# Both gate halves first, and their rank-16 products in two row groups, in the last stage of a four-layer decoder kernel

## The chip, the cores and the metric

The kernel runs on one core of a Trainium2 chip. The metric is the device time of one execution in microseconds, as the median of several runs.

## The reference

A decoder of four layers works on x of 8 x 128 tokens with 256 features. The change touches only the last block of the last layer, whose core is this (u is the normalised x, 1024 hidden features, rank R = 16):

```python
h1 = _rmsnorm(u, ln1_w)
attn = _attention(h1, Wq, Wk, Wv, Wo)          # 16 heads of 16, causal softmax
h2 = _rmsnorm(u, ln2_w)
mod = 0.1 * tanh(attn @ A)                     # 16 values per token
gate = h2 @ W_in_base.T + ((h2 @ A) * mod) @ B # rank-16 addition to the gate
out = (silu(gate) * (h2 @ W_up_base.T)) @ W_down.T
```

## The kernel before

The program is one long kernel with hand-written queues for TensorE (PE), VectorE (DVE), ScalarE (ACT), GpSimd (POOL) and the DMA queue. The last stage goes through eight units of 128 tokens in nine passes; pass i does the attention of unit i and the feed-forward part of unit i - 1. The 1024 hidden features are taken in two halves of 512. One PSUM bank takes the gates of a half, with the rank-16 products (`L3f_adapt`) added into it, and another takes its ups; both halves use the same two banks in turn. ScalarE makes SiLU of the gates, VectorE multiplies by the ups, and TensorE does the down products. Each queue is executed in its written order, so what a queue waits for also holds up what stands behind it.

Of the kernel before, what the change touches and what calls it, by code (L numbers as in the profile page):

```python
# [8 lines left out]
ACT = mybir.ActivationFunctionType  # L9
ALU = mybir.AluOpType  # L10
# [98 lines left out]
def build_program(nc, dram, out_d):  # L109
# [81 lines left out]
    w_A_d = dram['w_A_d']  # L191
    w_B_d = dram['w_B_d']
# [6 lines left out]
    with stack:  # L199
        sbuf = stack.enter_context(nc.sbuf_tensor('sbuf', [128, 53100], F32))  # L200
# [427 lines left out]

        w_qkv3 = view(sbuf, 20424, [2, 768])
        w_o3f = view(sbuf, 21960, [2, 256])  # L630
        w_A = view(sbuf, 22472, [2, 16])
        w_B = view(sbuf, 22504, [1024])
        w_in3 = view(sbuf, 23528, [2, 1024])
        w_up3 = view(sbuf, 25576, [2, 1024])
# [8 lines left out]
        L3f_hT = [view(sbuf, 36088 + 256 * a, [2, 128]) for a in range(3)]  # L643
        L3f_qT = view(sbuf, 36856, [2, 128])
        L3f_aoT = view(sbuf, 37112, [2, 128])
        L3f_woa = view(sbuf, 37368, [2, 16])
        L3f_md = view(sbuf, 37400, [128])
        L3f_t = view(sbuf, 37528, [128])
        L3f_g = [view(sbuf, 37656 + 512 * a, [512]) for a in range(2)]
# [9 lines left out]
        L3f_st = view(sbuf, 40332, [8, 12])  # L659
        L3f_S = view(psum, 2048, [4, 2, 2, 128])  # L660
        L3f_S8 = [view(psum, 2048 + 1024 * a, [8, 128]) for a in range(2)]
        L3f_gate = view(psum, 1536, [512])
        L3f_up = view(psum, 0, [512])
        L3f_front = view(psum, 1024, [512])
        L3f_mod = view(psum, 512, [128])
        L3f_low = view(psum, 640, [128])
        L3f_oT = view(psum, 768, [2, 128])
        L3f_woap = view(psum, 2560, [2, 16])

        L3x_unT = [view(sbuf, 40500 + 256 * p, [2, 128]) for p in range(2)]  # L670
        L3x_qm = [view(sbuf, 41012 + 256 * p, [256]) for p in range(2)]
# [207 lines left out]
        def _(sp):  # L879
# [165 lines left out]
            sp.wait_ge(resid_done, L2f_start['resid'] + 8)  # L1045
            sp.dma_start(w_qkv3[:, :, :], w_qkv3_d).then_inc(L3f_w_loaded, 16)
            sp.dma_start(w_o3f[:, :, :], w_o3f_d).then_inc(L3f_w_loaded, 16)
            sp.dma_start(w_A[:, :, :], w_A_d).then_inc(L3f_w_loaded, 16)
            sp.dma_start(w_B[0:16, :], w_B_d).then_inc(L3f_w_loaded, 16)
            sp.dma_start(w_in3[:, :, :], w_in3_d).then_inc(L3f_w_loaded, 16)  # L1050
            sp.dma_start(w_up3[:, :, :], w_up3_d).then_inc(L3f_w_loaded, 16)
            sp.dma_start(w_dn3[:, :, :], w_dn3_d).then_inc(L3f_w_loaded, 16)
# [386 lines left out]
        def _(act):  # L1439
# [767 lines left out]
            def L3f_exp(n, a):  # L2207
                act.wait_ge(sub_done, L3f_start['sub'] + 2 * n + a + 1)
                act.activation(L3f_P[a][:, :, :], L3f_P[a][:, :, :], ACT.Exp, scale=0.25).then_inc(exp_done, 1)
# [11 lines left out]
            def L3f_tanh(n):  # L2221
                act.wait_ge(mod_done, L3f_start['mod'] + n + 1)
                if n > 0:
                    act.wait_ge(t_done, L3f_start['t'] + n)
                act.activation(L3f_md[0:16, :], L3f_mod[0:16, :], ACT.Tanh).then_inc(tanh_done, 1)

            def L3f_silu(n, h):
                act.wait_ge(gate_done, L3f_start['gate'] + 2 * n + h + 1)
                if n > 0:
                    act.wait_ge(prod_done, L3f_start['prod'] + 2 * n + h - 1)  # L2230
                act.activation(L3f_g[h][:, :], L3f_gate[:, :], ACT.Silu).then_inc(silu_done, 1)

            act.wait_ge(L3f_w_loaded, 144)
            for i in range(9):
                if i == 6:
                    L3f_unT(0)
# [32 lines left out]
            for i in range(1, 9):  # L2269
                if i > 0:  # L2270
                    L3f_aoTc(i - 1)
                if i < 7:
                    L3f_unT(i + 1)
                if i > 0:
                    L3f_tanh(i - 1)
                    L3f_silu(i - 1, 0)
                if i < 8:
                    L3f_exp(i, 0)
                    L3f_exp(i, 1)
                if i < 7:  # L2280
                    L3f_qTc(i + 1)
                    L3f_vc(i + 1)
                if i > 0:
                    L3f_silu(i - 1, 1)
                if i < 8:
                    L3f_pTc(i, 0)
                    L3f_pTc(i, 1)
        @block.vector
        def _(dve):
# [1052 lines left out]
            def L3f_lowrank(n):  # L3342
                dve.wait_ge(tanh_done, n + 1)
                dve.wait_ge(low_done, L3f_start['low'] + n + 1)
                if n > 0:
                    dve.wait_ge(gate_done, L3f_start['gate'] + 2 * n)
                dve.scalar_tensor_tensor(L3f_t[0:16, :], L3f_md[0:16, :], 0.1, L3f_low[0:16, :], ALU.mult, ALU.mult).then_inc(t_done, 1)

            def L3f_product(n, h):
                dve.wait_ge(silu_done, L3f_start['silu'] + 2 * n + h + 1)  # L3350
                dve.wait_ge(up_done, L3f_start['up'] + 2 * n + h + 1)
                if n > 0:
                    dve.wait_ge(proj_done, L3f_start['proj'] + n)
                dve.tensor_tensor(L3f_m[:, h, :, :], L3f_up[:, :].rearrange('p (j s) -> p j s', j=4), L3f_g[h][:, :].rearrange('p (j s) -> p j s', j=4), ALU.mult).then_inc(prod_done, 1)

            def L3f_resid(n):
                dve.wait_ge(proj_done, L3f_start['proj'] + n + 1)
# [42 lines left out]
            for i in range(1, 9):  # L3400
                if i < 8:
                    L3f_max(i, 0)
                    L3f_sub(i, 0)
                if i > 0:
                    L3f_lowrank(i - 1)
                if i < 8:
                    L3f_max(i, 1)
                    L3f_sub(i, 1)
                if i > 0:
                    L3f_product(i - 1, 0)  # L3410
                if i < 8:
                    L3f_sums(i, 0)
                    L3f_sums(i, 1)
                if i < 7:
                    L3f_keys(i + 1)
                if i < 6:
                    L3f_hidden(i + 2)
                if i > 0:
                    L3f_product(i - 1, 1)
                    L3f_resid(i - 1)  # L3420
        @block.tensor
        def _(pe):
# [1095 lines left out]
            def L3f_modulate(n):  # L4518
                pe.wait_ge(cat_done, L3f_start['cat'] + n + 1)
                for c in range(2):  # L4520
                    last = pe.matmul(L3f_mod[0:16, :], L3f_woa[:, c, :], L3f_aoT[:, c, :], start=c == 0, stop=c == 1)
                last.then_inc(mod_done, 1)

            def L3f_lowT(n):
                pe.wait_ge(unT_done, L3f_start['unT'] + n + 1)
                if n == 0:
                    pe.wait_ge(resid_done, L3x_start['resid'] + 8)
                for c in range(2):
                    last = pe.matmul(L3f_low[0:16, :], w_A[:, c, :], L3f_hT[n % 3][:, c, :], start=c == 0, stop=c == 1)
                last.then_inc(low_done, 1)  # L4530

            def L3f_gates(n, h):
                if 2 * n + h > 0:
                    pe.wait_ge(silu_done, L3f_start['silu'] + 2 * n + h)
                for j in range(4):
                    for c in range(2):
                        pe.matmul(L3f_gate[:, 128 * j:128 * j + 128], w_in3[:, c, 512 * h + 128 * j:512 * h + 128 * j + 128], L3f_hT[n % 3][:, c, :], start=j == 0 and c == 0, stop=False)

            def L3f_ups(n, h):
                if 2 * n + h > 0:  # L4540
                    pe.wait_ge(prod_done, L3f_start['prod'] + 2 * n + h)
                for j in range(4):
                    for c in range(2):
                        last = pe.matmul(L3f_up[:, 128 * j:128 * j + 128], w_up3[:, c, 512 * h + 128 * j:512 * h + 128 * j + 128], L3f_hT[n % 3][:, c, :], start=c == 0, stop=c == 1)
                last.then_inc(up_done, 1)

            def L3f_adapt(n, h):
                pe.wait_ge(t_done, L3f_start['t'] + n + 1)
                for j in range(4):
                    last = pe.matmul(L3f_gate[:, 128 * j:128 * j + 128], w_B[0:16, 512 * h + 128 * j:512 * h + 128 * j + 128], L3f_t[0:16, :], start=False, stop=j == 3)  # L4550
                last.then_inc(gate_done, 1)

            def L3f_downs(n, h):
                pe.wait_ge(prod_done, L3f_start['prod'] + 2 * n + h + 1)
# [7 lines left out]
            for i in range(9):  # L4562
# [20 lines left out]
                    pe.wait_ge(L3x_unT_done, 8)  # L4583
                    L3f_uTr(0)
                if i == 6:
                    pe.wait_ge(L3f_w_loaded, 144)
                    L3f_qk(0)
            for i in range(9):
                if 0 < i < 8:
                    L3f_scores(i)  # L4590
                if i < 7:
                    L3f_uTr(i + 1)
                if i > 0:
                    L3f_modulate(i - 1)
                    L3f_gates(i - 1, 0)
                    L3f_ups(i - 1, 0)
                    L3f_adapt(i - 1, 0)
                if i < 8:
                    L3f_lowT(i)
                if i < 7:  # L4600
                    L3f_qk(i + 1)
                if i > 0:
                    L3f_gates(i - 1, 1)
                if i > 0:
                    L3f_ups(i - 1, 1)
                if i < 7:
                    L3f_value(i + 1)
                if i > 0:
                    L3f_adapt(i - 1, 1)
                    L3f_downs(i - 1, 0)  # L4610
                if i < 8:
                    L3f_pTr(i, 0)
                    L3f_pTr(i, 1)
                if i > 0:
                    L3f_downs(i - 1, 1)
                if i < 8:
                    L3f_pv(i)
# [139 lines left out]
```

## Time and profile before

| what | before |
|---|---|
| median of 3 runs | 2075.97 us (2075.38 to 2077.4) |
| the profiled execution's own time | 2066.57 us |
| its span in the trace | 2064.8 us |
| TensorE busy, whole span | 1811.5 us (88%) |
| VectorE busy, whole span | 1445.0 us (70%) |
| ScalarE busy, whole span | 1072.5 us (52%) |
| TensorE busy in the last 22.8 us | 18.90 us |

Compare the span with the time of the profiled execution, not with the median: the runs without a profile are counted a little longer. A busy share is an average over many stages; for one stage, read its own window. In a chain of waits, each row is what held up the end at that time. In a timeline each row is an instruction, or some alike in a row, with its start and its duration.

### The profile page before, as it was taken

The numbers are of one execution on the slowest core, as the hardware profiler recorded it, in microseconds if no ns is written. First come the engines' busy times: TensorE is split into PE (matmuls) and PEld (weight loads), VectorE is DVE, ScalarE is ACT, GpSimd is POOL, SyncE is SP. The second block draws the span as 40 slices with busy tenths as digits, with TensorE's granted clock in tenths as the row PEclk, the third lists the DMA queues.
The fourth block names the chain that finished last, engine by engine and source line by source line (L and its number), as shares of the span: only waits on it lengthen the run. The fifth ranks groups of instructions, "written<-read, shape, count | busy, mean of one in ns | idle before, by whom it ended". The sixth has DMA issues, their size and how long they took to land.

```text
span 2064.8 us, 29635 instructions
## 1 busy us (share of the span) xinstructions
PE 1811.5 (88%) x10694; PEld 1294.8 (63%) x10694; DVE 1445.0 (70%) x2364; ACT 1072.5 (52%) x2283; POOL 1125.0 (54%) x828
## 2 busy tenths in 40 slices
PE   7777779799999996899999999868888878998999
PEld 5111148555565674677777777767777665667887
DVE  5788952457553485777777776589999987867563
ACT  4444431344322165666666666557667556755443
POOL 3699950112495174755455545499999952223221
PEclk9788999789999999999999999989999999999999
DMA  4211001141200010110000001000000002000000
GB/s 161 54 36 36 0 1 41 39 184 42 95 29 0 0 30 24 43 33 1 1 1 1 1 1 41 21 1 1 1 1 1 27 1 84 1 1 1 6 9 9
DMA packets 20394, 54.78 MB, mean 27 GB/s; under 512 B 8095, under 2 KB 11848, under 8 KB 17944
## 3 DMA queue, kind: packets, MB, share of 16 engines
q1 hardware_dynamic: 20248, 52.88, 7.7%
q8 instruction: 86, 1.41, 0.3%
q14 instruction: 60, 0.49, 0.1%
HBM read 44.48 MB, written 1.05 MB: 22 GB/s over the span
## 4 chain that ended last, share of the span: by engine, by line
PE 55%; DVE 19%; POOL 10%; issue 8%; ACT 7%; SPq 1%; DMA 0%; DVEq 0%; POOLq 0%; ACTq 0%
POOL sbuf L1344 4%; PE psum L4085 4%; DVE sbuf L2361 4%; PE psum L4148 3%; PE psum L3916 3%; PE psum L3899 2%; PE psum L3891 2%; PE psum L4250 2%; PE psum L3544 2%; POOL sbuf L1352 1%; PE psum L4558 1%; PE psum L4117 1%; PE psum L4133 1%; DVE psum L3134 1%; PE psum L4089 1%
## 5 line engine op out<-in xcount | busy, mean ns | idle before, releaser
L1344 POOL TENSOR_TENSOR sbuf<-sbuf 128x1035 f32<-128x1035 f32 x128 | 248.2, 1967 | 0.9 <-ACT sbuf L1985 0.9
L4250 PE MATMUL psum<-sbuf 128*128 128x128 f32 (+1 forms) x1024 | 144.8, 291 | 60.9 <-ACT sbuf L2017 45.4
L2017 ACT ACTIVATE sbuf<-sbuf 128x1001 f32<-128x1001 f32 (+1 forms) x128 | 141.8, 1138 | 101.4 <-DVE sbuf L3142 69.1
L4250 PEld LDWEIGHTS psum<-sbuf 128*128 128x128 f32 (+1 forms) x1024 | 126.3, 153 | 82.3 <-ACT sbuf L2017 63.7
L1299 POOL TENSOR_TENSOR sbuf<-sbuf 128x512 f32<-128x512 f32 x64 | 66.7, 1042 | 185.0 <-DVE sbuf L3007 185.0
L1125 POOL TENSOR_TENSOR sbuf<-sbuf 128x1024 f32<-128x1024 f32 x64 | 150.0, 2355 | 17.0 <-DVE sbuf L2361 16.0
L2361 DVE TENSOR_TENSOR_SCAN sbuf<-psum,sbuf 128x1024 f32<-128x1024 f32 x64 | 144.6, 2278 | 14.3 <-POOL sbuf L1125 7.5
L1926 ACT ACTIVATE sbuf<-psum,sbuf 128x128 f32<-128x128 f32 x256 | 90.4, 365 | 107.3 <-DVE sbuf L3001 107.3
L3490 PE MATMUL psum<-sbuf 96*128 96x512 bf16 x256 | 83.7, 437 | 63.4 <-DVE sbuf L2361 35.4
L1490 ACT ACTIVATE psum<-psum,sbuf 128x1016 f32<-128x1016 f32 x64 | 68.9, 1081 | 122.4 <-PE psum L3490 122.4
L3134 DVE SCALAR_TENSOR_TENSOR psum<-sbuf,psum 128x1024 f32<-128x1024 f32 (+1 forms) x96 | 122.3, 1274 | 12.3 <-PE psum L4240 5.3
L4085 PE MATMUL psum<-sbuf 128*128 128x512 f32 x256 | 122.1, 600 | 3.5 <-POOL sbuf L1295 3.5
L3142 DVE TENSOR_TENSOR sbuf<-psum,sbuf 128x1024 f32<-128x1024 f32 (+1 forms) x96 | 116.4, 1212 | 3.3
L4148 PE MATMUL psum<-sbuf 128*128 128x256 bf16 x768 | 94.6, 273 | 14.4 <-POOL sbuf L1307 14.2
L3490 PEld LDWEIGHTS psum<-sbuf 96*128 96x128 bf16 x256 | 18.7, 103 | 141.3 <-DVE sbuf L2361 67.1
L1305 POOL TENSOR_TENSOR sbuf<-sbuf 128x512 f32<-128x512 bf16 x64 | 74.5, 1163 | 49.7 <-DVE sbuf L3020 48.1
L4148 PEld LDWEIGHTS psum<-sbuf 128*128 128x128 bf16 x768 | 71.3, 98 | 39.9 <-POOL sbuf L1307 30.6
L1418 POOL TENSOR_TENSOR sbuf<-sbuf 128x1024 f32<-128x1024 f32 x16 | 30.8, 1944 | 120.1 <-DVE sbuf L3340 120.1
L2996 DVE TENSOR_TENSOR sbuf<-psum,sbuf 128x512 f32<-128x512 f32 x64 | 44.3, 692 | 57.1 <-ACT sbuf L1910 57.1
L1307 POOL TENSOR_TENSOR sbuf<-sbuf 128x512 bf16<-128x512 f32 x64 | 81.1, 1268 | 5.0
L1352 POOL TENSOR_TENSOR sbuf<-sbuf 128x1024 f32<-128x1024 f32 (+1 forms) x32 | 68.9, 2153 | 20.9 <-DVE sbuf L3134 20.9
L3523 PE MATMUL psum<-sbuf 128*32 128x512 f32 x256 | 76.8, 730 | 3.9 <-POOL sbuf L1125 3.8
(681 smaller groups left out, 4953.2 us busy)
## 6 DMA issues: line engine op xcount, KB each, us to landing
sbuf<-sbuf SPq DMA_DIRECT2D x50, 128.0 KB, 2.4
sbuf<-w_gu_d SPq DMA_DIRECT2D x2, 2048.0 KB, 11.5
sbuf<-w_p_d SPq DMA_DIRECT2D x8, 512.0 KB, 3.8
sbuf<-w_qkv_d SPq DMA_DIRECT2D x3, 768.0 KB, 4.5
sbuf<-w_e_d SPq DMA_DIRECT2D x1, 2048.0 KB, 7.9
sbuf<-w_dn_d SPq DMA_DIRECT2D x1, 2048.0 KB, 18.1
sbuf<-w_q_d SPq DMA_DIRECT2D x1, 2048.0 KB, 7.9
sbuf<-w_qx_d SPq DMA_DIRECT2D x1, 2048.0 KB, 12.4
```

The lines of the kernel that those rows point to most:

```text
L1125: pool.tensor_tensor(L0a_hc[i % 4][:, :], L0a_hs[i % 2][:, :], L0a_Cr[g % 4][:, :], ALU.mult).then_inc(hc_done, 1)
L1344: pool.tensor_tensor(P_r[g % 7][:, :, :], rows.unsqueeze(2).to_broadcast([128, 23, 45]), cols.unsqueeze(1).to_broadcast([128, 23, 45]), AL ...
L1352: pool.tensor_tensor(Q_r[g % 6][:, 0:w], M_r[L2f_pool_items(g) % 2][:, 0:w], Pf_r[g % 7][:, o:o + w], ALU.mult).then_inc(poolprod_done, 1)
L1926: last = act.activation(prob[:, h, :], L2x_s[:, h, :], ACT.Exp, bias=smax[:, h:h + 1], accum_out=esum[:, h:h + 1])
L2017: act.activation(Q_r[g % 6][:, 0:w], Q_r[g % 6][:, 0:w], ACT.Silu, scale=q8_p[n % 2][:, h:h + 1]).then_inc(silu_done, 1)
L2361: dve.tensor_tensor_scan(L0a_hs[i % 2][:, :], L0a_dAf[i % 2][:, :], L0a_us[i % 3][:, :], 0.0, ALU.mult, ALU.add).then_inc(scan_done, 1)
L3134: dve.scalar_tensor_tensor(M[:, 0:w], Pf_r[g % 7][:, o:o + w], t8_p[n % 2][:, h, 7:8], zps[:, 0:w], ALU.is_ge, ALU.mult).then_inc(mask_don ...
L3142: dve.tensor_tensor(Q_r[g % 6][:, 0:w], Mps[:, 0:w], Pf_r[g % 7][:, o:o + w], ALU.mult).then_inc(prod_done, 1)
L3490: last = pe.matmul(out[:, 512 * h:512 * h + 512], rows, L0a_stack[g % 4][0:96, a, 512 * h:512 * h + 512], start=True, stop=True)
L4085: last = pe.matmul(L2x_q[:, :, :], xs[:, vq, c, :], wq[:, c, 512 * g:512 * g + 512], start=c == 0, stop=c == 1)
L4148: last = pe.matmul(L2x_out[:, :], cat16[:, h, :], w_p3[p][:, 4 * (i % 8) + h, :], start=i % 8 == 0 and h == 0 and p == 0, stop=i % 8 == 7 ...
L4250: last = pe.matmul(Gps[0:m, c, :], Q_r[g % 6][:, 128 * c:128 * c + m], ident[:, :], start=h == 0 and c % 4 == 0, stop=h == 7, skip_group_c ...
```

## The change

The gates of both halves get a PSUM bank each and are done one after the other. The rank-16 products of both halves follow in one function, half 0 from partitions 0 to 15 and half 1 from partitions 32 to 47, by turns; for this the small weights are loaded in copies and the low-rank tiles have 48 rows. The ups of a half go into the bank of its gates, so they wait for its SiLU. On ScalarE both SiLUs stand behind both exponentials; on VectorE the first product stands behind the sums and the keys; on TensorE the first downs stand behind the transposes of the probabilities.

```diff
+        L3f_half = [view(psum, (1536, 0)[h], [512]) for h in range(2)]
...
-            sp.dma_start(w_A[:, :, :], w_A_d).then_inc(L3f_w_loaded, 16)
-            sp.dma_start(w_B[0:16, :], w_B_d).then_inc(L3f_w_loaded, 16)
+            for copy in range(3):
+                sp.dma_start(w_A[:, :, 16 * copy:16 * copy + 16], w_A_d).then_inc(L3f_w_loaded, 16)
+            for h in range(2):
+                sp.dma_start(w_B[32 * h:32 * h + 16, :], w_B_d).then_inc(L3f_w_loaded, 16)
...
@@ ScalarE, pass i
                 if i > 0:
                     L3f_tanh(i - 1)
-                    L3f_silu(i - 1, 0)
                 if i < 8:
                     L3f_exp(i, 0)
                     L3f_exp(i, 1)
+                if i > 0:
+                    L3f_silu(i - 1, 0)
+                    L3f_silu(i - 1, 1)
                 if i < 7:
                     L3f_qTc(i + 1)
                     L3f_vc(i + 1)
-                if i > 0:
-                    L3f_silu(i - 1, 1)
...
@@ VectorE, pass i
-                if i > 0:
-                    L3f_product(i - 1, 0)
-                if i < 8:
                     L3f_sums(i, 0)
                     L3f_sums(i, 1)
                 if i < 7:
                     L3f_keys(i + 1)
+                if i > 0:
+                    L3f_product(i - 1, 0)
...
@@ TensorE
+            def L3f_adapt(n):
+                pe.wait_ge(t_done, L3f_start['t'] + n + 1)
+                for j in range(4):
+                    for h in range(2):
+                        last = pe.matmul(L3f_half[h][:, 128 * j:128 * j + 128], w_B[32 * h:32 * h + 16, 512 * h + 128 * j:512 * h + 128 * j + 128], L3f_t[32 * h:32 * h + 16, :], start=False, stop=j == 3)
+                last.then_inc(gate_done, 1)
 
             def L3f_ups(n, h):
-                if 2 * n + h > 0:
-                    pe.wait_ge(prod_done, L3f_start['prod'] + 2 * n + h)
+                pe.wait_ge(silu_done, L3f_start['silu'] + 2 * n + h + 1)
...
@@ TensorE, pass i
                 if i > 0:
                     L3f_modulate(i - 1)
                     L3f_gates(i - 1, 0)
-                    L3f_ups(i - 1, 0)
-                    L3f_adapt(i - 1, 0)
+                    L3f_gates(i - 1, 1)
+                    L3f_adapt(i - 1)
                 if i < 8:
                     L3f_lowT(i)
                 if i < 7:
                     L3f_qk(i + 1)
                 if i > 0:
-                    L3f_gates(i - 1, 1)
-                if i > 0:
+                    L3f_ups(i - 1, 0)
                     L3f_ups(i - 1, 1)
                 if i < 7:
                     L3f_value(i + 1)
-                if i > 0:
-                    L3f_adapt(i - 1, 1)
-                    L3f_downs(i - 1, 0)
                 if i < 8:
                     L3f_pTr(i, 0)
                     L3f_pTr(i, 1)
                 if i > 0:
+                    L3f_downs(i - 1, 0)
                     L3f_downs(i - 1, 1)
```

## Rows read from the trace of the kernel before

**Rows 1.** Busy time by window (window: length, PE, PEld, DVE, ACT, POOL, clock, DMA).

```profile
1976.00:1998.00 22.00, 21.65 (x192) 18.75 (x192) 12.76 (x16) 10.06 (x17) 5.92 (x5) 1.00 0.02 8
```

**Rows 2.** Chain of waits, last stage (start us, us, what): scores, rank-16 products, ups.

```profile
1984.14 1.07 PE psum L4498 x16
...
1989.89 1.10 PE psum L4550 x8
...
2037.32 2.05 PE psum L4544 x16
```

**Rows 3.** Timeline of VectorE and ScalarE, one unit: subtraction, exponentials, SiLU's load, SiLU.

```profile
1991.63 1.22 DVE L3330 TENSOR_TENSOR sbuf<-sbuf 128x1024 f32<-128x1024 f32 x1
...
1992.92 2.00 ACT L2209 ACTIVATE sbuf<-sbuf 128x1024 f32<-128x1024 f32 x2
...
1999.05 1.28 ACT L2231 ACT_TABLE_LOAD   x1
2000.34 0.60 ACT L2231 ACTIVATE sbuf<-psum 128x512 f32<-128x512 f32 x1
```

More of the change, by code:

```diff
@@ L630, in build_program @@
         w_o3f = view(sbuf, 21960, [2, 256])
-        w_A = view(sbuf, 22472, [2, 16])
+        w_A = view(sbuf, 29680, [2, 48])
         w_B = view(sbuf, 22504, [1024])
@@ L645, in build_program @@
         L3f_aoT = view(sbuf, 37112, [2, 128])
-        L3f_woa = view(sbuf, 37368, [2, 16])
+        L3f_woa = view(sbuf, 29776, [2, 48])
         L3f_md = view(sbuf, 37400, [128])
@@ L661, in build_program @@
         L3f_S8 = [view(psum, 2048 + 1024 * a, [8, 128]) for a in range(2)]
-        L3f_gate = view(psum, 1536, [512])
-        L3f_up = view(psum, 0, [512])
+        L3f_half = [view(psum, (1536, 0)[h], [512]) for h in range(2)]
         L3f_front = view(psum, 1024, [512])
@@ L667, in build_program @@
         L3f_oT = view(psum, 768, [2, 128])
-        L3f_woap = view(psum, 2560, [2, 16])
+        L3f_woap = view(psum, 2560, [2, 48])
         L3x_unT = [view(sbuf, 40500 + 256 * p, [2, 128]) for p in range(2)]
@@ L2224, in L3f_tanh @@
                     act.wait_ge(t_done, L3f_start['t'] + n)
-                act.activation(L3f_md[0:16, :], L3f_mod[0:16, :], ACT.Tanh).then_inc(tanh_done, 1)
+                act.activation(L3f_md[0:48, :], L3f_mod[0:48, :], ACT.Tanh).then_inc(tanh_done, 1)
             def L3f_silu(n, h):
-                act.wait_ge(gate_done, L3f_start['gate'] + 2 * n + h + 1)
+                act.wait_ge(gate_done, L3f_start['gate'] + n + 1)
                 if n > 0:
                     act.wait_ge(prod_done, L3f_start['prod'] + 2 * n + h - 1)
-                act.activation(L3f_g[h][:, :], L3f_gate[:, :], ACT.Silu).then_inc(silu_done, 1)
-            act.wait_ge(L3f_w_loaded, 144)
+                act.activation(L3f_g[h][:, :], L3f_half[h][:, :], ACT.Silu).then_inc(silu_done, 1)
+            act.wait_ge(L3f_w_loaded, 192)
             for i in range(9):
@@ L3345, in L3f_lowrank @@
                 if n > 0:
-                    dve.wait_ge(gate_done, L3f_start['gate'] + 2 * n)
-                dve.scalar_tensor_tensor(L3f_t[0:16, :], L3f_md[0:16, :], 0.1, L3f_low[0:16, :], ALU.mult, ALU.mult).then_inc(t_done, 1)
+                    dve.wait_ge(gate_done, L3f_start['gate'] + n)
+                dve.scalar_tensor_tensor(L3f_t[0:48, :], L3f_md[0:48, :], 0.1, L3f_low[0:48, :], ALU.mult, ALU.mult).then_inc(t_done, 1)
             def L3f_product(n, h):
@@ L3353, in L3f_product @@
                     dve.wait_ge(proj_done, L3f_start['proj'] + n)
-                dve.tensor_tensor(L3f_m[:, h, :, :], L3f_up[:, :].rearrange('p (j s) -> p j s', j=4), L3f_g[h][:, :].rearrange('p (j s) -> p j s', j=4), ALU.mult).then_inc(prod_done, 1)
+                dve.tensor_tensor(L3f_m[:, h, :, :], L3f_half[h][:, :].rearrange('p (j s) -> p j s', j=4), L3f_g[h][:, :].rearrange('p (j s) -> p j s', j=4), ALU.mult).then_inc(prod_done, 1)
             def L3f_resid(n):
@@ L4520, in L3f_modulate @@
                 for c in range(2):
-                    last = pe.matmul(L3f_mod[0:16, :], L3f_woa[:, c, :], L3f_aoT[:, c, :], start=c == 0, stop=c == 1)
+                    last = pe.matmul(L3f_mod[0:48, :], L3f_woa[:, c, :], L3f_aoT[:, c, :], start=c == 0, stop=c == 1)
                 last.then_inc(mod_done, 1)
@@ L4528, in L3f_lowT @@
                 for c in range(2):
-                    last = pe.matmul(L3f_low[0:16, :], w_A[:, c, :], L3f_hT[n % 3][:, c, :], start=c == 0, stop=c == 1)
+                    last = pe.matmul(L3f_low[0:48, :], w_A[:, c, :], L3f_hT[n % 3][:, c, :], start=c == 0, stop=c == 1)
                 last.then_inc(low_done, 1)
             def L3f_gates(n, h):
-                if 2 * n + h > 0:
-                    pe.wait_ge(silu_done, L3f_start['silu'] + 2 * n + h)
+                if n > 0:
+                    pe.wait_ge(prod_done, L3f_start['prod'] + 2 * n + h - 1)
@@ L4535, in L3f_gates @@
                 for j in range(4):
                     for c in range(2):
-                        pe.matmul(L3f_gate[:, 128 * j:128 * j + 128], w_in3[:, c, 512 * h + 128 * j:512 * h + 128 * j + 128], L3f_hT[n % 3][:, c, :], start=j == 0 and c == 0, stop=False)
+                        pe.matmul(L3f_half[h][:, 128 * j:128 * j + 128], w_in3[:, c, 512 * h + 128 * j:512 * h + 128 * j + 128], L3f_hT[n % 3][:, c, :], start=j == 0 and c == 0, stop=False)
+            def L3f_adapt(n):
[4 more added lines that the diff above has]
+                last.then_inc(gate_done, 1)
@@ L4539, in L3f_ups @@
             def L3f_ups(n, h):
-                if 2 * n + h > 0:
-                    pe.wait_ge(prod_done, L3f_start['prod'] + 2 * n + h)
+                pe.wait_ge(silu_done, L3f_start['silu'] + 2 * n + h + 1)
                 for j in range(4):
                     for c in range(2):
-                        last = pe.matmul(L3f_up[:, 128 * j:128 * j + 128], w_up3[:, c, 512 * h + 128 * j:512 * h + 128 * j + 128], L3f_hT[n % 3][:, c, :], start=c == 0, stop=c == 1)
+                        last = pe.matmul(L3f_half[h][:, 128 * j:128 * j + 128], w_up3[:, c, 512 * h + 128 * j:512 * h + 128 * j + 128], L3f_hT[n % 3][:, c, :], start=c == 0, stop=c == 1)
@@ L4545, in L3f_ups @@
                 last.then_inc(up_done, 1)
[L4547 to L4551, printed above, removed]
             def L3f_downs(n, h):
@@ L4585, in _ @@
                 if i == 6:
-                    pe.wait_ge(L3f_w_loaded, 144)
+                    pe.wait_ge(L3f_w_loaded, 192)
                     L3f_qk(0)
```

## The prediction

> The change acts in the last stage. There TensorE sets the pace: in a steady 22 us window it is busy for 21.65 us [rows 1], and one unit of 128 tokens takes about 21.9 us.
>
> What it removes: the two rank-16 groups of four products cost 1.10 us each [rows 2]. In two row groups by turns I expect the eight to take about 1.0 us, because the scores, eight products of 256 columns in four row groups, take 1.07 us [rows 2]. That is 1.1 us less work per unit, and 0.2 to 0.3 us of present idle time can go too.
>
> What it adds: the ups now wait for SiLU, and on ScalarE SiLU stands behind both exponentials. The scores end at 1985.21 [rows 2] and the second subtraction at 1992.85 [rows 3], 7.64 us later. Then follow the second exponential (1.0), SiLU's table load (1.28) and SiLU (0.60) [rows 3]: the first ups can start 10.6 to 10.7 us after the scores. By then TensorE has little to do. The first rank-16 product began 4.68 us after the scores [rows 2] and does so again, with gates in place of ups; with 1.0 for the pairs, 0.5 for the low-rank input and 1.8 for the next queries and keys it is out of work at 8.0. It idles 2.6 us, and each of six passes grows by about 1.1 us.
>
> In the seventh pass no next unit fills the wait. Before, its second ups began 8.25 us after the scores, at 2037.32 [rows 2]; now both ups start at 10.7, about 3 us lost. The ending, without exponentials, gains 1.3 us. Sum: 6 x 1.1 + 3.0 - 1.3 = +8.3 us.
>
> The strongest way to a faster kernel: if SiLU needed no reload behind the exponentials, the ups would start 1.28 us earlier in seven passes, and the kernel would take 2075 us.
>
> I predict 2084 us, range 2080 to 2088; faster by over 0.2% 0.04, within 0.2% 0.10, slower 0.86.

## The result, and the profile after

The changed kernel is slower by about twice what was forecast.

| what | before | changed |
|---|---|---|
| median of 22 runs each | 2073.51 us | 2087.91 us |
| ratio, 95% interval | | 1.0072 (1.0054 to 1.0089) |
| the profiled execution's own time | 2066.57 us | 2075.78 us |
| its span | 2064.8 us | 2074.1 us |
| start of the scores of the first full pass | 1896.43 us | 1890.91 us |
| from there to the end of the span | 168.4 us | 183.2 us |

The spans differ by 9.3 us, the last stage by 14.8 us. The code ahead of the stage does not have the same length in each execution: over the seven traces read here, the scores of the first full pass start between 1890.9 and 1907.1 us. So the stage is compared from its own start, and whole times only over several runs. An execution's time is 1.7 to 1.9 us longer than the span of its own trace; what else lies between a trace and a median is the spread of the executions (2058.1 to 2081.5 us for the kernel before), and a profiled one can lie above the median too (2075.66 us beside 2067.44 in an experiment below). One execution of a later experiment, 2231 us at a mean granted clock of 0.82, was in a slower state and stands in no ratio.

The busy times of the changed kernel in two windows of 23 us (columns as in [rows 1]), which answer to the window of before there:

```profile
1979.00:2002.00 23.00, 20.65 (x181) 18.28 (x180) 11.87 (x14) 10.09 (x17) 5.45 (x4) 0.93 0.02 7
2002.00:2025.00 23.00, 20.65 (x195) 18.29 (x194) 13.14 (x17) 10.09 (x17) 5.70 (x4) 1.00 0.02 7
```

TensorE had 0.35 us without work in 22 us; now it has 2.35 us in 23 us. And the granted clock of TensorE (a share of 2.4 GHz), 1.00 in the window of before, is 0.93 in one window and 1.00 in the other. The timeline of the changed kernel (start, duration, engine, line; in brackets the idle time before it and what ended it) shows one pass with the queues that lead to the ups, the ups of all seven full passes, and the rows that bound the first six passes and the seventh. Line numbers have moved: L4543 is now the rank-16 products and L4550 the ups.

```profile
1890.91 1.15 PE L4498 MATMUL psum<-sbuf 32*128 32x256 f32 x16
...
1902.76 5.41 PE L4550 MATMUL psum<-sbuf 128*128 128x128 f32 x32 [2.35 <-ACT sbuf L2232]
...
1927.02 3.84 PE L4550 MATMUL psum<-sbuf 128*128 128x128 f32 x32 [2.35 <-ACT sbuf L2232]
...
1949.71 5.47 PE L4550 MATMUL psum<-sbuf 128*128 128x128 f32 x32 [2.35 <-ACT sbuf L2232]
...
1974.02 5.47 PE L4550 MATMUL psum<-sbuf 128*128 128x128 f32 x32 [2.35 <-ACT sbuf L2232]
...
1986.50 1.15 PE L4498 MATMUL psum<-sbuf 32*128 32x256 f32 x16
...
1992.28 1.16 PE L4543 MATMUL psum<-sbuf 16*128 16x128 f32 x16
...
1993.93 2.05 PE L4482 MATMUL psum<-sbuf 128*128 128x128 f32 x16
1994.06 1.23 DVE L3331 TENSOR_TENSOR sbuf<-sbuf 128x1024 f32<-128x1024 f32 x1
1995.32 1.06 ACT L2210 ACTIVATE sbuf<-sbuf 128x1024 f32<-128x1024 f32 x1 [2.78 <-DVE sbuf L3331]
1996.40 1.28 ACT L2232 ACT_TABLE_LOAD   x1
1997.69 1.09 ACT L2232 ACTIVATE sbuf<-psum 128x512 f32<-128x512 f32 x2
...
1998.34 5.41 PE L4550 MATMUL psum<-sbuf 128*128 128x128 f32 x32 [2.35 <-ACT sbuf L2232]
...
2022.59 3.84 PE L4550 MATMUL psum<-sbuf 128*128 128x128 f32 x32 [2.35 <-ACT sbuf L2232]
...
2033.44 1.15 PE L4498 MATMUL psum<-sbuf 32*128 32x256 f32 x16
...
2045.28 5.81 PE L4550 MATMUL psum<-sbuf 128*128 128x128 f32 x32 [4.70 <-ACT sbuf L2232]
...
2056.22 1.08 PE L4515 MATMUL psum<-sbuf 128*32 128x128 f32 x32
```

Read it from the middle. The scores end at 1987.7. The second subtraction (L3331) ends at 1995.3, then come the second exponential, the table load and SiLU, the chain that [rows 3] had the durations of, and the ups start at 1998.34, 10.7 us after the scores. TensorE's queries and keys (L4482) were done at 1996.0, so it idles 2.35 us. That much was forecast.

What was not is in the durations: the same 16 products (32 records, two for each product) take 3.84 us in two passes and 5.41 to 5.81 us in five. The busy time of TensorE and its granted clock in short windows (window: length, PE busy, clock, DMA share, GB/s) around a slow one and a quick one:

```profile
1998.00:1999.00 1.00, 0.66 (x3) 0.62 0.00 0
1999.00:2000.00 1.00, 1.00 (x7) 0.50 0.03 8
...
2001.00:2002.00 1.00, 1.00 (x8) 0.67 0.00 0
2002.00:2003.00 1.00, 1.00 (x11) 1.00 0.00 0
...
2022.00:2024.00 2.00, 1.41 (x12) 1.00 0.00 0
```

After the wait of 2.35 us the clock fell to its lower level, 1.2 GHz (0.50), for some 3 us of the ups, and rose again; ahead of the ups that start at 2022.59 the same wait left it at 2.4 GHz. A share of 0.93 over 23 us hides a stretch in which every product takes twice its time.

The 14.8 us of the stage add up from these rows and three of the kernel before: the first scores, those of the seventh pass, and the weighted values (L4515) behind them.

```profile
1896.43 1.15 PE L4498 MATMUL psum<-sbuf 32*128 32x256 f32 x16
...
2027.88 1.15 PE L4498 MATMUL psum<-sbuf 32*128 32x256 f32 x16
...
2045.79 1.08 PE L4515 MATMUL psum<-sbuf 128*32 128x128 f32 x32
```

Six passes took 131.45 us (1896.43 to 2027.88) and take 142.53 us (1890.91 to 2033.44); 6.4 us of the 11.1 us are the four slow ups among them (5.41 + 5.47 + 5.47 + 5.41 less 4 x 3.84), and what is left is 0.78 us for each pass, 4.7 us. The seventh pass, from its scores to these values, went from 17.91 to 22.78 us, of which 1.97 us is its slow ups and 2.9 us the longer wait. The ending is 1.1 us shorter. So: 4.7 + 2.9 - 1.1 = 6.4 us (rounded) for the order of the work, and 6.4 + 2.0 = 8.4 us for the clock.

### The profile page after: what moved, and what is told of

It reads as the page before. It is cut to its first block, busy times and chain, and to the rows that moved or that the text cites. A ratio compares the mean times of both kernels' runs of the same rounds, so it can differ in the third digit from the quotient of the medians.

```text
span 2074.1 us, 29636 instructions
## 1 busy us (share of the span) xinstructions
PE 1805.3 (87%) x10694; PEld 1297.3 (63%) x10694; DVE 1446.6 (70%) x2364; ACT 1069.9 (52%) x2281; POOL 1124.3 (54%) x828
## 4 chain that ended last, share of the span: by engine, by line
PE 54%; DVE 19%; POOL 11%; issue 8%; ACT 7%; SPq 1%; DMA 0%; DVEq 0%; POOLq 0%; ACTq 0%
POOL sbuf L1345 4%; PE psum L4085 4%; DVE sbuf L2362 3%; PE psum L4148 3%; PE psum L3916 2%; PE psum L3899 2%; PE psum L3891 2%; PE psum L4250 2%; PE psum L3544 2%; PE psum L4550 2%; POOL sbuf L1353 2%; PE psum L4558 1%; PE psum L4117 1%; PE psum L4133 1%; POOL sbuf L1126 1%
```

## The experiments

Two questions were open: whether the wait is what makes the ups slow (the rival: the ups now write into banks that SiLU and the products have just read, behind paired rank-16 products), and whether the place of SiLU is what makes the wait.

### The wait filled with products that nobody needs

```diff
+            def L3f_fill(i, count):
+                pe.wait_ge(mask_done, L3f_start['mask'] + 2 * i + 2)
+                for k in range(count):
+                    pe.matmul(L3f_S8[0][:, k % 4, :], w_up3[:, 0, 128 * (k % 8):128 * (k % 8) + 128], L3f_hT[(i - 1) % 3][:, 0, :], start=True, stop=True)
...
                 if i < 7:
                     L3f_qk(i + 1)
+                if 0 < i < 8:
+                    L3f_fill(i, 10 if i < 7 else 20)
                 if i > 0:
                     L3f_ups(i - 1, 0)
```

> The changed kernel, with the wait filled: behind the next queries and keys TensorE does 10 further 128x128x128 products (20 in the seventh pass) into a free score bank; their results are thrown away. Theory (the wait for SiLU lets the clock fall): no idle time of 2.35 us is left, the granted clock stays at 1.00 under the ups, all 32 ups take about 3.84 us in every pass instead of 5.4 to 5.8 in five of seven; the ups still start 10.7 us after the scores, so passes stay at 22.7 us. The kernel gains about 8 us on the changed one and ends at a ratio near 1.003 to before. Rival (the ups are slow for writing into the banks that SiLU and the products have just read, or after the paired rank-16 products): both are still there, the ups stay at 5.4 us in most passes, and the ratio stays near 1.007.

In its timeline the fill (L4549) ends about 0.1 us ahead of the ups (L4555), which take 3.84 us in all seven passes; two of them:

```profile
2001.98 2.40 PE L4549 MATMUL psum<-sbuf 128*128 128x128 f32 x20
2004.49 3.84 PE L4555 MATMUL psum<-sbuf 128*128 128x128 f32 x32
...
2045.10 4.73 PE L4549 MATMUL psum<-sbuf 128*128 128x128 f32 x40
2049.88 3.84 PE L4555 MATMUL psum<-sbuf 128*128 128x128 f32 x32
```

The stage took 174.8 us (1901.89 to 2076.7), 8.4 us less than in the changed kernel. Banks and pairs are as they were, so the rival falls for the stage. The whole time did not follow: 2082.29 us, a ratio of 1.0074 (1.0047 to 1.0100), where 1.003 was expected and the changed kernel lay at 1.0072. In the trace the stage began 11 us later than in the changed kernel's trace, in code that both share. That called for the changed kernel and this one side by side, below.

### SiLU ahead of the exponentials

```diff
+                if i > 0:
+                    L3f_silu(i - 1, 0)
+                    L3f_silu(i - 1, 1)
                 if i < 8:
                     L3f_exp(i, 0)
                     L3f_exp(i, 1)
-                if i > 0:
-                    L3f_silu(i - 1, 0)
-                    L3f_silu(i - 1, 1)
```

> The changed kernel with ScalarE's order alone changed: both SiLUs ahead of both exponentials. Theory (the place of SiLU behind the exponentials and its table load is the cause): the first ups no longer wait, they start about 8.1 us after the scores; the exponentials come later and the next keys are ready at 12.5 us, so a short idle time of under 1 us is left ahead of the values; six passes take 21.1 to 21.5 us, the seventh about 20, the ending stays short. Sum about 4 us under before, a ratio of 0.996 to 0.999, about 18 us under the changed kernel. Rival (ups in the gates' banks, behind both SiLUs and both gates, are what costs): ups and SiLUs still take turns in the banks, and the ratio stays above 1.004.

It took 2067.44 us, before on the same chip 2068.65 us: a ratio of 0.9977 (0.9953 to 1.0001). Its timeline in one pass, all engines, shows the order turned round:

```profile
1972.16 1.15 PE L4498 MATMUL psum<-sbuf 32*128 32x256 f32 x16
...
1975.02 1.28 ACT L2232 ACT_TABLE_LOAD   x1
...
1977.94 1.16 PE L4543 MATMUL psum<-sbuf 16*128 16x128 f32 x16
1979.15 1.08 ACT L2232 ACTIVATE sbuf<-psum 128x512 f32<-128x512 f32 x2 [2.85 <-PE psum L4543]
...
1980.25 1.28 ACT L2210 ACT_TABLE_LOAD   x1
...
1981.49 3.74 PE L4550 MATMUL psum<-sbuf 128*128 128x128 f32 x32
1981.55 2.00 ACT L2210 ACTIVATE sbuf<-sbuf 128x1024 f32<-128x1024 f32 x2
...
1986.05 1.13 PE L4488 MATMUL psum<-sbuf 128*128 128x256 f32 x4 [0.82 <-DVE sbuf L3319]
...
1993.47 1.15 PE L4498 MATMUL psum<-sbuf 32*128 32x256 f32 x16
```

SiLU waits for the rank-16 products alone: its own table load, at 1975.02, is done long before, and the load for the exponentials follows SiLU. So the ups start 8.2 us after the scores without idle time. What is left is 0.82 us ahead of the values, for the next keys. The pass takes 21.31 us (1972.16 to 1993.47), against 21.91 before and 22.7 to 24.3 in the changed kernel, and the stage 166.7 us (1907.10 to 2073.8), against 168.4 before. Gates first, paired rank-16 products and ups in the gates' banks are all still in it, so none of them is what costs; the place of SiLU is.

### The pairing alone undone, first try

```diff
-w_B[32 * h:32 * h + 16, 512 * h + 128 * j:512 * h + 128 * j + 128], L3f_t[32 * h:32 * h + 16, :]
+w_B[0:16, 512 * h + 128 * j:512 * h + 128 * j + 128], L3f_t[0:16, :]
```

> The changed kernel with the pairing alone undone: the rank-16 products of both halves come from partitions 0 to 15, one after the other, about 2.2 us instead of 1.1. Theory (SiLU sets when the ups start): the ups still start 10.7 us after the scores, so the longer products only shorten the idle time from 2.35 to about 1.25 us and no pass grows; only the ending grows, by 1.1 us. If a shorter idle time spares the clock, the kernel is faster than the changed one by up to 6 us (ratio 1.004 to 1.006); if it does not, the ratio is 1.007 to 1.008. Rival (TensorE's work still bounds the passes): each of seven passes grows by 1.1 us, the ratio goes to about 1.011.

The ratio was 1.0086 (1.0055 to 1.0118), from four executions. Both the 1.007 to 1.008 expected if the clock is not spared and the rival's 1.011 lie inside the interval, so it does not tell what sets the passes. The trace for that comes with the runs below.

### The changed kernel, the filled one and the unpaired one on one chip

> The changed kernel as it is, beside the next two on one chip, for a second trace. Theory (idle time ahead of the ups lets the clock fall): the idle time of 2.35 us stands in six passes and about 4.7 us in the seventh, and the ups are slow (5.4 to 5.8 us, clock 0.5 in them) in most of the seven, not always in the same ones; from the scores of the first full pass to the end the trace takes 180 to 187 us (before 168.4, first trace of the changed kernel 183.2). Rival (something ahead of the last stage): the last stage is the same as before's and the code ahead of it is longer.

> The wait filled once more (10 products whose results are thrown away, 20 in the seventh pass), now with the changed kernel on the same chip. The first such kernel had no slow ups and took 174.8 us from the scores of the first full pass to the end, 8.4 us less than the changed one, yet its whole time lay at a ratio of 1.0074, with the code ahead of the stage some us longer. Theory (the clock after the wait costs 8 us, and what lies ahead of the stage differs from execution to execution): the last stage takes 174.8 us again, and on one chip the whole time lies 4 to 9 us under the changed kernel's. Rival (the fill gives its gain back elsewhere, or the clock costs nothing on the whole): the whole time equals the changed kernel's within 2 us.

> The pairing alone undone, once more, for a trace: the eight rank-16 products one after the other from partitions 0 to 15. Theory (SiLU sets when the ups start): the eight take about 2.2 us, the ups still start 10.7 us after the scores, the idle time is 1.2 to 1.3 us in six passes, passes with full clock take 22.7 us as those of the changed kernel do; the ending grows by 1.1 us. If 1.2 us of idle time are too few for the clock to fall, the stage takes about 176 to 178 us, with a slow seventh pass; if not, about 184. Rival (TensorE's work bounds the passes): passes of 23.8 us.

All three shared one set of runs of the kernel before (median 2073.69 us):

| kernel | median | ratio, 95% interval | stage in the trace |
|---|---|---|---|
| changed | 2087.04 us | 1.0059 (1.0037 to 1.0081) | 183.8 us |
| wait filled | 2077.98 us | 1.0017 (0.9994 to 1.0041) | 174.8 us |
| pairing undone | 2081.27 us | 1.0032 (1.0000 to 1.0063) | 179.7 us |

The filled kernel is 9.1 us faster than the changed one by the medians (4 to 9 us were expected), and 9.0 us shorter in the stage (0.9 us of them because the changed kernel's trace begins the stage with scores at a low clock, 2.08 us instead of 1.15; the slow ups make the other 8.1). The stage of its two traces agrees to 0.1 us, with all 14 ups at 3.84 us and, in the short window over one of them (PE busy, clock, DMA share, GB/s), the full clock:

```profile
2029.00:2033.00 4.00, 3.88 (x35) 1.00 0.00 0
```

The interval of its first six executions (1.0047 to 1.0100) does not meet that of these twelve. About half of the distance is the kernel before, which took 2068.65 us on the other chip and 2073.69 us on this one; the filled kernel itself was 4.3 us slower there. Its trace of then does not show why: it is of the quickest of the six executions (2078.40 us), with the same stage, and quicker than the one traced here (2080.57 us). That stays open. So the gain of the stage stands in two traces, that of the whole time in one comparison, the one on a single chip.

In the changed kernel's second trace the timeline has slow ups in other passes than in the first, again in five of seven; the two quick ones, and the seventh:

```profile
1910.36 3.84 PE L4550 MATMUL psum<-sbuf 128*128 128x128 f32 x32 [2.36 <-ACT sbuf L2232]
...
2005.87 3.84 PE L4550 MATMUL psum<-sbuf 128*128 128x128 f32 x32 [2.35 <-ACT sbuf L2232]
...
2052.88 5.57 PE L4550 MATMUL psum<-sbuf 128*128 128x128 f32 x32 [4.70 <-ACT sbuf L2232]
```

The timeline of the kernel without the pairing, the ups of a steady pass and of the seventh, and the ending:

```profile
2023.52 3.84 PE L4550 MATMUL psum<-sbuf 128*128 128x128 f32 x32 [1.47 <-ACT sbuf L2232]
...
2046.21 5.37 PE L4550 MATMUL psum<-sbuf 128*128 128x128 f32 x32 [3.81 <-ACT sbuf L2232]
...
2062.63 2.05 PE L4543 MATMUL psum<-sbuf 16*128 16x128 f32 x16
2065.37 5.46 PE L4550 MATMUL psum<-sbuf 128*128 128x128 f32 x32 [0.69 <-ACT sbuf L2232]
```

The eight rank-16 products take 2.05 us instead of 1.16, and the wait is shorter by 0.88 us: 1.47 us (1.2 to 1.3 us were expected). The passes stay at 22.69 us (1988.99 to 2011.68), so TensorE's work does not bound them. And after waits of 1.47 us the ups were slow in none of six passes. Only the seventh pass and the ending have slow ups. By the stage, the kernel with the slower products is 4.1 us faster than the changed one, yet with 179.7 us it is 2 us over what was expected for spared clocks (176 to 178 us): the slow ups of the ending, 1.6 us, and scores at the lower clock at its start, 0.9 us, were not foreseen. By the whole time it lies 5.8 us under the changed kernel; its first four executions lay at 1.0086, and the two intervals just overlap.

## Why the prediction had the right sign and half the size

The forecast was 2084 us against 2075.97, 8 us more. Measured, over 22 runs of each, was a ratio of 1.0072 (1.0054 to 1.0089), about 15 us on 2073.5 us.

**The main cause** of the slower kernel is one new wait: TensorE's ups wait for SiLU, and ScalarE does SiLU behind both exponentials and a table load. It costs twice: TensorE idles, and in most passes its clock is at 1.2 GHz for some 3 us afterwards. Of the 14.8 us by which the last stage grew, the new order of the work makes 6.4 us and the clock 8.4 us. With only SiLU put ahead of the exponentials, the rest of the change in place, a pass took 21.3 us instead of 22.7 to 24.3, and the kernel 2067.4 us beside 2068.7 us for the kernel before.

**When the ups can start** was forecast as 10.6 to 10.7 us after the scores, from the durations of the subtractions, an exponential (1.0 us), the table load (1.28 us) and SiLU (0.60 us). Measured: 10.7 us. The Trainium skill, "ScalarE: Activation LUTs", section "What ACT_TABLE_LOAD costs", has 1283 ns for the load itself, as this trace does; it adds a drain, about 2.66 us for each switch in all. Here the exponential ended at 1996.38 and SiLU began at 1997.69, so the switch took 1.31 us, and the measurement decides.

**That pairing the rank-16 products saves 1.1 us of work** was right by the rows (two groups of four took 1.10 us each before, the eight take 1.16 us now), but in the seven full passes it saves no time: TensorE only reaches the wait sooner. With the products back in one row group, 2.05 us for the eight, the passes took the same 22.69 us at full clock, and the stage was even shorter, 179.7 us against 183.8: six waits, now 1.47 us long, were followed by no slow ups.

**The size of the wait** was put at 2.6 us, with TensorE out of work 8.0 us after the scores. It is 2.35 us in six passes, as the work lasts 8.3 us. A pass was to grow by 1.1 us and grew by 0.78 us at full clock, 4.7 us over six instead of 6.6. The seventh pass was to lose 3.0 us and lost 2.9; the ending was to gain 1.3 us and gained 1.1. These terms sum to 6.4 us, where 8.3 was forecast.

**The step that failed** is what the sum left out: it let the wait cost its idle time alone, and so priced the ups behind it at 3.84 us for both halves, their duration at full clock. They took 5.4 to 5.8 us in five of seven passes, at a granted clock of 0.50 within them, which makes 8.4 us of the 14.8 us by which the last stage grew. That the wait brings the clock down, and not the shared banks or the pairs, was shown by filling it: with 10 products more in each wait (20 in the seventh pass), their results thrown away, all ups took 3.84 us at full clock, the stage was 8.4 us shorter than in the changed kernel's first trace and 9.0 us shorter than in its second, and on one chip that kernel took 2078.0 us beside 2087.0 for the changed one. Its first six executions, on another chip, lay at a ratio of 1.0074 (1.0047 to 1.0100) to before, no lower than the changed kernel's 1.0072, though the one traced had the same short stage; why stays open. The Trainium skill, "TensorE: Matmul & The Clock Gate", section "HAM oscillation — how this bites in real kernels", tells of a matmul kernel whose waits for data drop the clock to half and which pays for it at every wait. The traces here agree that a wait can do this, but not that each one does: the ups were slow in 8 of 12 passes that wait 2.35 us, and the measurement decides.

**The other side named in the forecast**, that SiLU would need no reload behind the exponentials, did not come: the load stands in all seven full passes.

## What to carry to other kernels

Work that is taken off an engine gained nothing here, as the next thing in its queue waited for another engine: look first at what the new order makes it wait for, through the whole of the other queue, table loads included. A wait of a TensorE that was nearly always busy may have to be priced twice, once as idle time and once as work at half clock behind it; if it can't be removed, even useless products in it can pay, here 8.4 to 9.0 us of the stage. Where the code ahead differs by several microseconds between executions, compare a stage from its own start.

## What the runs showed of the hardware that was not expected

- The clock does not fall with every wait of the same length. After 2.35 us of idle time the ups were slow in 4 of 6 passes in each of two traces, not in the same ones; after 3.8 to 4.7 us in all three passes seen, after 1.47 us in none of six, and behind the fill, with about 0.1 us, in none of 14. With SiLU ahead of the exponentials, TensorE once waited 2.49 us in the seventh pass, and the clock stayed at 1.00.
- The length of the wait is not all that counts. In the ending of the kernel with one row group the ups took 5.46 us after only 0.69 us of idle time, behind rank-16 products that took 2.05 us. Its clock in short windows there (PE busy, clock, DMA share, GB/s):

```profile
2064.00:2065.00 1.00, 0.68 (x7) 1.00 0.00 0
2065.00:2066.00 1.00, 0.63 (x5) 1.00 0.00 0
2066.00:2068.00 2.00, 2.00 (x14) 0.63 0.04 8
2068.00:2070.00 2.00, 2.00 (x12) 0.52 0.00 0
```

  The clock was full through the wait and fell when the ups had already begun; it was back at 1.00 from 2070 on. With the paired products ahead, 1.16 us, the ups behind the same wait took 3.84 us in all five traces. Whether the products in one row group are the reason was not tried. In the changed kernel, too, the clock once fell with the ups under way: it was 1.00 from 1949 to 1950, with ups from 1949.71 on, and 0.50 from 1951 to 1953.
- Eight rank-16 products, by turns in two row groups and two banks, took 1.16 us, and 2.05 us in one row group. Four alone took 1.10 us before, so most of the time of one group is hidden behind the other.
